# TensorE's order of work at the start of an iteration: strip A's third plane, high steps, ahead of its first plane's low steps

## The chip, the cores and the metric

The kernel runs on all 8 cores of one Trainium2 chip, one image of the batch on each core; the cores exchange nothing. The metric is the device time in microseconds of the slowest core. Three runs of the kernel before gave 901.89, 904.26 and 904.74 us, a median of 904.26 us.

## What is computed

One layer: a channel layer norm and relu of x, 25 iterations of a non-negative factorisation with a grouped 3x3 convolution (4 groups of 24 channels), then a layer norm, an MLP (96 to 384 to 96) and a residual. Nearly all of the time is in the 25 iterations:

```
def body(i, h):
    recon = conv_transpose2d(h, w, padding, groups)
    ratio = x / (recon + EPS)
    h = h * conv2d(ratio, w, padding, groups)
    h = h / (h.sum(axis=1, keepdims=True) + EPS)
    return h
```

## The kernel before

The 56 rows of the image are cut into two strips, A (7 row slots) and B (7 slots, 8 with the halo); each strip has 4 planes, one for each channel group. A slot holds 4 image rows on the 128 partitions. A plane of one strip is one PSUM bank: 128 x 392 or 128 x 448 elements.

An iteration (the loop at L569 on TensorE) is: the transposed convolution of the 8 planes (L462, float16), the ratio (ScalarE takes a logarithm and an exponential of the result as a first reciprocal, L705 and L711; VectorE refines it, L951 and L957; GpSimd multiplies it by x, L392), the convolution of the 8 planes (L503, float32), the product with h (VectorE, L966), the sum over channels (L400, L403, L512, L519, L523) and the division by it (L979, L980, L983).

The transposed convolution takes h as a high part and a low part, both float16. For each plane there are nine steps of two 64-column matmuls that run side by side, one reads `h_odd`, the other `h_even`. `transposed_high` issues the first six steps, which read the high part; `transposed_low` issues the last three, which read the low part, and signals `recon_done`. In the loop the planes' parts are issued in an order that is written out by hand; each engine works through its own list in order.

How the parts become ready, for strip A at the end of an iteration: VectorE normalises plane g (L983). ScalarE writes the high part of `h_even` (L731). `h_odd` is the same data moved by one slot in partitions: for planes 0 and 3 ScalarE makes that copy (L737, L741), for planes 1 and 2 VectorE does (L989, L993). GpSimd computes the low part (L408), and SyncE moves it to `h_odd` by two DMAs for each group of planes (L316, L317). The groups of strip A are plane 0, planes 1 and 2 together, and plane 3. `transposed_low` waits for both DMAs of its group.

ScalarE's list at the start of an iteration is: the logarithm for B's channel sum, high part and copies of plane A3, high part of B0, `recon_log` of A0 (which waits for `recon_done`), high parts of B1, B2 and B3, the exponential of A0, then the planes A1, A2, B0 and on. Later it copies B's ratios (L720, L721), for which `conv` of strip B waits.

The PSUM bank of plane 2 of strip A also holds the channel sum of strip A, which VectorE reads until it has normalised plane A3; its copy of plane A2 (L993), for which `transposed_high` of A2 waits, stands behind that in its list.

Of the kernel before, what the change touches and what calls it, by code (L numbers as in the profile page):

```python
# [36 lines left out]
A, B = range(STRIPS)  # L37
# [13 lines left out]
def build_nnmf_block(nc, x_shifted, x_phases, w_taps, ln_params, w1, b1, w2, b2, out):  # L51
# [17 lines left out]
    with ExitStack() as ctx:  # L69
# [207 lines left out]
        def shifted_by_dve(it, s, g):  # L277

            planes = [n for n in range(GROUPS) if s == B or n not in BY_ACT]
            return it * len(planes) + planes.index(g) + 1  # L280

        def low_group(s, g):

            return next(group for group in LOW_GROUPS[s] if g in group)
# [154 lines left out]
        def _(pe):  # L439
# [14 lines left out]
            def transposed_steps(it, s, g, steps):  # L454

                a, e = R_CUT[s], R_CUT[s + 1]
                dst = recon_bank(s, g)
                for n in steps:
                    h_part, w_part, kx = TRANSPOSED_STEPS[n]
                    col = 1 + 2 - kx  # L460
                    for tile, src in ((0, h_odd), (64, h_even)):
                        last = pe.matmul(dst[tile:tile + 64], wt_t[:, w_part, g, kx, :, :]  # L462
                                         .rearrange("p a b -> p (a b)"),
                                         src[:, g, h_part, a:e, col:col + W],
                                         start=n == 0, stop=n == len(TRANSPOSED_STEPS) - 1, skip_group_check=True)
                return last

            def transposed_high(it, s, g):
                if it > 0 and s == A and g in BY_ACT:
                    pe.wait_ge(hi_by_act, (it - 1) * len(BY_ACT) + BY_ACT.index(g) + 1)  # L470
                elif it > 0:
                    pe.wait_ge(hi_by_dve[s], shifted_by_dve(it - 1, s, g))
                transposed_steps(it, s, g, range(0, HIGH_STEPS))

            def transposed_low(it, s, g):
                if it > 0:
                    pe.wait_ge(lo_shifted[s][low_group(s, g)[0]], it * SHIFT_DMA)
                transposed_steps(it, s, g, range(HIGH_STEPS, len(TRANSPOSED_STEPS))).then_inc(recon_done[s], 1)

            def transposed_first(s, g):  # L480

                a, e = R_CUT[s], R_CUT[s + 1]
                for n in range(HIGH_STEPS):
                    _, w_part, kx = TRANSPOSED_STEPS[n]
                    col = 1 + 2 - kx
                    for tile, src in ((0, h_odd), (64, h_even)):
                        last = pe.matmul(recon_bank(s, g)[tile:tile + 64], wt_t[:, w_part, g, kx, :, :]
                                         .rearrange("p a b -> p (a b)"),
                                         src[:, g, 0, a:e, col:col + W],
                                         start=n == 0, stop=n == HIGH_STEPS - 1, skip_group_check=True)  # L490
                last.then_inc(recon_done[s], 1)

            def conv(it, s, g, between=None):
                pe.wait_ge(r_by_act, nth(it, g))
                if s == A:
                    pe.wait_ge(r_by_dma[g], (it + 1) * SHIFT_DMA)
                a, e = H_CUT[s], H_CUT[s + 1]
                dst = conv_bank(s, g)
                for kx in range(3):
                    if kx == 2 and between:  # L500
                        between()
                    for tile, src in ((0, r_even), (64, r_odd)):
                        last = pe.matmul(dst[tile:tile + 64], wt_c[:, g, kx, :, :].rearrange("p a b -> p (a b)"),  # L503
                                         src[:, g, a:e, kx:kx + W],
                                         start=kx == 0, stop=kx == 2, skip_group_check=True)
                last.then_inc(conv_done[s], 1)

            def channel_total(it):

                pe.wait_ge(total_done, it + 1)  # L510
                for tile in (0, 64):
                    last = pe.matmul(channel_bank(A)[tile:tile + 64], negones[:, tile:tile + 64], usum[:, h_slots(A), :],  # L512
                                     start=True, stop=True, skip_group_check=True)
                last.then_inc(chan_done[A], 1)

            def channel_sum(it, s):
                pe.wait_ge(part_done[s], (it + 1) * 2)
                for tile in (0, 64):
                    pe.matmul(channel_bank(s)[tile:tile + 64], negones[:, tile:tile + 64], usum[:, h_slots(s), :],  # L519
                              start=True, stop=False, skip_group_check=True)  # L520
                pe.wait_ge(u_ready[s], nth(it, GROUPS - 1))
                for tile in (0, 64):
                    last = pe.matmul(channel_bank(s)[tile:tile + 64], negones[:, tile:tile + 64],  # L523
                                     h_plane(s, GROUPS - 1), start=False, stop=True, skip_group_check=True)
                last.then_inc(chan_done[s], 1)
# [5 lines left out]
            def y_mean(s):  # L531
                ones_sum(sum_bank(s, h_size(s)), [h_plane(s, g) for g in range(GROUPS)],
                         before_each=lambda g: pe.wait_ge(y_ready, s * GROUPS + g + 1)).then_inc(y_mean_done, 1)
# [35 lines left out]
            for it in range(N_ITER):  # L569
                if it > 0:  # L570
                    channel_sum(it - 1, B)
                    transposed_high(it, A, 0)
                    transposed_high(it, A, 1)
                    transposed_low(it, A, 0)
                    transposed_high(it, A, 2)
                    transposed_high(it, A, 3)
                    transposed_low(it, A, 1)
                    transposed_low(it, A, 2)
                    transposed_low(it, A, 3)
                    for g in range(GROUPS):  # L580
                        transposed_high(it, B, g)
                        transposed_low(it, B, g)
                conv(it, B, 0)
                if it == 0:
                    pe.wait_ge(x_inverted[A], 1)
                    transposed_first(A, 3)
                conv(it, A, 0)
                if it == 0:
                    pe.wait_ge(x_inverted[B], 1)
                    transposed_first(B, 3)  # L590
                for g in range(1, GROUPS):
                    conv(it, A, g)
                conv(it, B, 1, between=lambda: channel_total(it))
                conv(it, B, 2)
                if it == LAST:
                    y_mean(A)
                conv(it, B, 3)
# [548 lines left out]
```

## Time and profile before

| | |
|---|---|
| median of three runs | 904.26 us |
| the profiled execution | 902.85 us |
| its span on the slowest core (core 7) | 900.4 us |
| spans of the 8 cores | 893.6 to 900.4 us |
| TensorE matmul busy | 863.2 us, 96% |
| VectorE, ScalarE, GpSimd busy | 680.5, 562.1, 493.6 us |
| granted TensorE clock, mean of a core | 0.988 to 0.994 of full |

The profile is that of core 7 where nothing else is said. Times of the timeline count from the start of the span. An iteration is named by the number `it` of the loop; iteration 5 begins its transposed convolution at 192.84 us, iteration 12 at 416.66 us.

### The profile page before, as it was taken

The numbers are of one execution on the slowest core, as the hardware profiler recorded it, in microseconds if no ns is written. First come the engines' busy times: TensorE is split into PE (matmuls) and PEld (weight loads), VectorE is DVE, ScalarE is ACT, GpSimd is POOL, SyncE is SP. The second block draws the span as 40 slices with busy tenths as digits, with TensorE's granted clock in tenths as the row PEclk, the third lists the DMA queues.
The fourth block names the chain that finished last, engine by engine and source line by source line (L and its number), as shares of the span: only waits on it lengthen the run. The fifth ranks groups of instructions, "written<-read, shape, count | busy, mean of one in ns | idle before, by whom it ended". The sixth has DMA issues, their size and how long they took to land.

```text
span 900.4 us, 17119 instructions; the slowest of 8 cores (893.6 to 900.4 us)
## 1 busy us (share of the span) xinstructions
PE 863.2 (96%) x6566; PEld 421.1 (47%) x6566; DVE 680.5 (76%) x1321; ACT 562.1 (62%) x1061; POOL 493.6 (55%) x521
## 2 busy tenths in 40 slices
PE   9899999999999999999999999999999999999678
PEld 5434544544554454454455455445445544544234
DVE  5977877977887797787788779779778877977631
ACT  2756756856766675685576567568567756855252
POOL 4346655756665575565666567557566656754000
PEclk9999999999999999999999999999999999999799
DMA  4032212311311221131121122123112212211242
GB/s 117 16 100 66 57 41 51 74 35 40 74 48 45 55 65 39 45 74 39 38 71 48 44 57 60 40 49 74 39 41 69 53 39 57 65 39 45 74 153 77
DMA packets 58001, 52.11 MB, mean 58 GB/s; under 512 B 15456, under 2 KB 57536, under 8 KB 57792
## 3 DMA queue, kind: packets, MB, share of 16 engines
q1 hardware_dynamic: 51696, 48.67, 21.3%
q10 hardware_dynamic: 6224, 2.36, 1.1%
q8 instruction: 51, 0.84, 0.4%
q14 instruction: 30, 0.25, 0.1%
HBM read 6.63 MB, written 4.42 MB: 12 GB/s over the span
## 4 chain that ended last, share of the span: by engine, by line
PE 71%; DVE 11%; DMA 6%; ACT 5%; POOL 4%; issue 2%; SPq 1%; DVEq 0%; POOLq 0%
PE ps L503 35%; PE ps L462 27%; DMA h_odd<-h_even 4%; PE ps L448 3%; DVE h L983 3%; PE ps L512 2%; DVE h L966 2%; POOL h_even L408 2%; DVE ps L980 1%; POOL usum L403 1%; DVE ps L979 1%; POOL xseed L392 1%; PE ps L632 1%; PE ps L617 1%; DVE h_odd L993 1%
## 5 line engine op out<-in xcount | busy, mean ns | idle before, releaser
L503 PE MATMUL ps<-r_even,wt_c 128*64 128x392 f32 x1200 | 406.9, 494 | 5.0 <-ACT r_odd L721 3.9
L503 PE MATMUL ps<-r_odd,wt_c 128*64 128x392 f32 x1200 | 407.0, 494 | 0.0
L462 PE MATMUL ps<-h_odd,wt_t 128*64 128x392 f16 (+1 forms) x1728 | 322.8, 344 | 8.6 <-DMA h_odd<-h_even 8.4
L462 PE MATMUL ps<-h_even,wt_t 128*64 128x392 f16 (+1 forms) x1728 | 322.8, 344 | 0.0
L503 PEld LDWEIGHTS ps<-r_even,wt_c 128*64 128x64 f32 x1200 | 161.1, 136 | 217.3 <-issue 195.3
L392 POOL TENSOR_TENSOR xseed<-xn,seed 128x448 f32<-128x448 f32 (+1 forms) x200 | 214.1, 1087 | 74.8 <-ACT seed L711 62.1
L462 PEld LDWEIGHTS ps<-h_odd,wt_t 128*64 128x64 f16 x1728 | 185.2, 109 | 139.7 <-DMA h_odd<-h_even 22.3
L408 POOL TENSOR_TENSOR h_even<-h,h_even 128x392 f16<-128x392 f32 x192 | 167.8, 889 | 62.3 <-ACT h_even L731 61.7
L966 DVE SCALAR_TENSOR_TENSOR h<-ps,h 128x392 f32<-128x392 f32 x192 | 106.0, 562 | 107.4 <-PE ps L503 107.1
L462 PEld LDWEIGHTS ps<-h_even,wt_t 128*64 128x64 f16 x1728 | 185.2, 109 | 1.2
L503 PEld LDWEIGHTS ps<-r_odd,wt_c 128*64 128x64 f32 x1200 | 161.1, 136 | 11.0 <-issue 11.0
L957 DVE SCALAR_TENSOR_TENSOR r_even<-ps,xseed 128x392 f32<-128x392 f32 (+1 forms) x200 | 117.0, 595 | 34.8 <-POOL xseed L392 31.5
L400 POOL TENSOR_TENSOR usum<-h 128x392 f32<-128x392 f32 x50 | 51.0, 1020 | 140.4 <-DVE h L966 133.8
L731 ACT ACTIVATE h_even<-h 128x392 f16<-128x392 f32 x192 | 95.9, 524 | 44.7 <-DVE h L983 43.8
L650 ACT ACTIVATE norm<-ps,guard 128x392 f32<-128x392 f32 (+1 forms) x56 | 33.0, 589 | 140.7 <-PE ps L512 120.9
L705 ACT ACTIVATE seed<-ps,guard 128x448 f32<-128x448 f32 (+1 forms) x200 | 118.2, 600 | 2.3
L951 DVE SCALAR_TENSOR_TENSOR ps<-ps,seed 128x392 f32<-128x392 f32 (+1 forms) x200 | 114.5, 595 | 1.8 <-ACT seed L711 1.0
L711 ACT ACTIVATE seed<-seed 128x448 f32<-128x448 f32 (+1 forms) x200 | 107.7, 550 | 4.8
L983 DVE SCALAR_TENSOR_TENSOR h<-h,ps 128x392 f32<-128x392 f32 x200 | 105.3, 558 | 3.2
L993 DVE COPY h_odd<-h_even 64x392 f16<-64x392 f16 x144 | 80.5, 559 | 1.9
L720 ACT ACTIVATE r_odd<-r_even 64x392 f32<-64x392 f32 x100 | 52.9, 529 | 40.8 <-DVE r_even L957 39.6
L403 POOL TENSOR_TENSOR usum<-usum,h 128x392 f32<-128x392 f32 x50 | 50.8, 1016 | 48.0 <-DVE h L966 46.1
(84 smaller groups left out, 590.1 us busy)
## 6 DMA issues: line engine op xcount, KB each, us to landing
h_odd<-h_even SPq DMA_DIRECT2D x288, 52.5 KB, 2.0
r_odd<-r_even SPq DMA_DIRECT2D x100, 101.5 KB, 2.1
r_odd<-r_even SPq DMA_DIRECT2D x100, 87.0 KB, 2.2
h_odd<-h_even SPq DMA_DIRECT2D x48, 105.0 KB, 2.3
x_res<-in_x_phases_dram SPq DMA_DIRECT2D x1, 1568.0 KB, 9.0
y_scratch<-h SPq DMA_DIRECT2D x2, 784.0 KB, 7.9
n_scratch<-xn SPq DMA_DIRECT2D x2, 784.0 KB, 5.5
m_n<-n_scratch SPq DMA_DIRECT2D x8, 147.0 KB
```

The lines of the kernel that those rows point to most:

```text
L392: pool.tensor_tensor(seed_plane(xseed, g, s), xn_plane(s, g), seed_plane(seed, g, s), ALU.mult)\
L408: pool.tensor_tensor(low, h_plane(s, g), high, ALU.subtract).then_inc(lo_ready[s], 1)
L462: last = pe.matmul(dst[tile:tile + 64], wt_t[:, w_part, g, kx, :, :] .rearrange("p a b -> p (a b)"), src[:, g, h_part, a:e, col:col + W], ...
L503: last = pe.matmul(dst[tile:tile + 64], wt_c[:, g, kx, :, :].rearrange("p a b -> p (a b)"), src[:, g, a:e, kx:kx + W], start=kx == 0, stop ...
L705: act.activation(seed_plane(seed, g, s), recon_bank(s, g), ACT.Ln, bias=guard[:, eps:eps + 1], scale=-1.0).then_inc(recon_logged[s], 1)
L711: act.activation(dst, dst, ACT.Exp, scale=-1.0).then_inc(seed_ready[s], 1)
L731: act.activation(h_even[:, g, 0, h_slots(s), 2:2 + W], h_plane(s, g), ACT.Copy)\
L951: dve.scalar_tensor_tensor(prod, prod, -eps, seed_plane(seed, g, s), ALU.add, ALU.mult)\
L957: dve.scalar_tensor_tensor(r_even[:, g, r_slots(s), 1:1 + W], recon_bank(s, g), 2.0, seed_plane(xseed, g, s), ALU.add, ALU.mult).then_inc( ...
L966: dve.scalar_tensor_tensor(h_plane(s, g), conv_bank(s, g), -1.0 / W_SCALE, h_plane(s, g), ALU.mult, ALU.mult).then_inc(u_ready[s], 1)
L983: dve.scalar_tensor_tensor(h_plane(s, g), h_plane(s, g), H_SCALE, channel_bank(s), ALU.mult, ALU.mult).then_inc(h_ready[s], 1)
L993: dve.tensor_copy(h_odd[0:64, g, 0, a + 1:e + 1, 2:2 + W], h_even[64:128, g, 0, a:e, 2:2 + W])\
```

## The change

On TensorE, in every iteration but the first, `transposed_high(it, A, 2)` moves from behind `transposed_low(it, A, 0)` to ahead of it. The same instructions are issued with the same waits; no other engine's list changes.

```diff
                     channel_sum(it - 1, B)
                     transposed_high(it, A, 0)
                     transposed_high(it, A, 1)
+                    transposed_high(it, A, 2)
                     transposed_low(it, A, 0)
-                    transposed_high(it, A, 2)
                     transposed_high(it, A, 3)
                     transposed_low(it, A, 1)
```

## Rows read from the trace of the kernel before

**Rows 1.** The page: span, busy time, DMA queues, costly groups, DMA issues.

```profile
span 900.4 us, 17119 instructions; the slowest of 8 cores (893.6 to 900.4 us)
...
PE 863.2 (96%) x6566; PEld 421.1 (47%) x6566; DVE 680.5 (76%) x1321; ACT 562.1 (62%) x1061; POOL 493.6 (55%) x521
...
q8 instruction: 51, 0.84, 0.4%
...
L462 PE MATMUL ps<-h_odd,wt_t 128*64 128x392 f16 (+1 forms) x1728 | 322.8, 344 | 8.6 <-DMA h_odd<-h_even 8.4
...
h_odd<-h_even SPq DMA_DIRECT2D x288, 52.5 KB, 2.0
```

**Rows 2.** The cores' spans and granted clocks.

```profile
core 2: 899.5 us, clock 0.988
...
core 4: 900.3 us, clock 0.989
...
core 7: 900.4 us, clock 0.991
```

**Rows 3.** TensorE's waits, 287 to 610 us: total us, times, longest us.

```profile
PE ps L462 <- DMA h_odd<-h_even: 6.6, 10, 0.9
PE ps L512 <- DVE usum L973: 0.4, 1, 0.4
```

**Rows 4.** TensorE's timeline, start of B's channel sum before iterations 5, 8, 18.

```profile
191.47 0.88 PE L519 MATMUL ps<-usum,negones 128*64 128x392 f32 x4
...
286.47 0.88 PE L519 MATMUL ps<-usum,negones 128*64 128x392 f32 x4
...
609.01 0.55 PE L519 MATMUL ps<-usum,negones 128*64 128x392 f32 x2
```

**Rows 5.** Core 2: the same before iterations 8, 18, and its waits between.

```profile
285.55 0.88 PE L519 MATMUL ps<-usum,negones 128*64 128x392 f32 x4
...
606.28 0.88 PE L519 MATMUL ps<-usum,negones 128*64 128x392 f32 x4
...
PE ps L462 <- DMA h_odd<-h_even: 4.4, 10, 0.8
```

**Rows 6.** TensorE's timeline, iteration 5: high A0, low A0, first convolution.

```profile
192.84 0.34 PE L462 MATMUL ps<-h_odd,wt_t 128*64 128x392 f16 x1
...
194.88 0.34 PE L462 MATMUL ps<-h_odd,wt_t 128*64 128x392 f16 x1
...
195.22 0.33 PE L462 MATMUL ps<-h_odd,wt_t 128*64 128x392 f16 x1
...
206.15 0.54 PE L503 MATMUL ps<-r_even,wt_c 128*64 128x392 f32 x1
```

**Rows 7.** TensorE's timeline, iteration 12: high A0, end of high A1, low A0.

```profile
416.66 0.34 PE L462 MATMUL ps<-h_odd,wt_t 128*64 128x392 f16 x1
...
418.53 0.33 PE L462 MATMUL ps<-h_even,wt_t 128*64 128x392 f16 x1
419.74 0.36 PE L462 MATMUL ps<-h_odd,wt_t 128*64 128x392 f16 x1 [0.88 <-DMA h_odd<-h_even]
```

**Rows 8.** The chain that ended last, in iteration 12: start, us, what.

```profile
416.61 3.09 DMA h_odd<-h_even
```

**Rows 9.** DMA queues, 416 to 421 us (iteration 12).

```profile
q8 instruction: 1, 0.02, 1.2%
```

**Rows 10.** VectorE's timeline, iteration 5: end of the copy of A2.

```profile
194.14 0.27 DVE L993 COPY h_odd<-h_even 64x392 f16<-64x392 f16 x1
```

**Rows 11.** ScalarE's timeline, iteration 5.

```profile
196.69 0.57 ACT L705 ACTIVATE seed<-ps,guard 128x392 f32<-128x392 f32 x1
197.16 0.94 ACT L731 ACTIVATE h_even<-h 128x392 f16<-128x392 f32 x2
199.40 0.53 ACT L731 ACTIVATE h_even<-h 128x392 f16<-128x392 f32 x1 [1.30 <-DVE h L983]
...
205.51 0.58 ACT L721 ACTIVATE r_odd<-r_even 64x448 f32<-64x448 f32 x1
```

**Rows 12.** Iteration 11, ScalarE's timeline: the logarithm of A0.

```profile
388.05 0.59 ACT L705 ACTIVATE seed<-ps,guard 128x392 f32<-128x392 f32 x1
```

**Rows 13.** Iteration 11, TensorE's timeline: low A0, its first and third step.

```profile
387.31 0.36 PE L462 MATMUL ps<-h_odd,wt_t 128*64 128x392 f16 x1 [0.95 <-DMA h_odd<-h_even]
...
387.67 0.33 PE L462 MATMUL ps<-h_odd,wt_t 128*64 128x392 f16 x1
```

## The prediction

> **What bounds the kernel now.** I read the page first. TensorE is busy for 863.2 of 900.4 us [rows 1], and no other engine comes near. So the time is TensorE's list of work and the places where it stops. The list is not changed in length, so only stops can be won. The group at L462 names them: 8.6 us of idle time, nearly all ended by the DMAs that fill `h_odd` with the low parts [rows 1]. That sum is the ceiling of the whole idea: 8.6 of 900, a little under 1%.
>
> The waits by stretch say where these stops are. Between 287 and 610 us, which is the ten iterations 8 to 17, there are ten of them, one in each iteration, 6.6 us in all and none over 0.9 [rows 3]. TensorE's timeline of iteration 12 shows one: high A0 begins at 416.66, the last step of high A1 begins at 418.53, and the first step of low A0 only at 419.74 [rows 7]. The chain that ended last says what it waited for: the second DMA of plane A0, issued at 416.61 and landed 3.09 us later, at 419.70 [rows 8]. In iteration 5 there is no stop: low A0 begins 2.04 us after high A0 [rows 6], which is just twelve steps of 0.17 us, while in iteration 12 it is 3.08 us after. One step is therefore 0.17 us, and the stop of iteration 12 costs 3.08 - 2.04 = 1.04 us of TensorE's issue.
>
> Why the same DMA takes 2.0 us as the median of 288 [rows 1] and 3.09 here: the DMA queues of 416 to 421 us hold one packet of the queue that carries instructions [rows 9]. That queue has 51 packets with 0.84 MB on the page, 16.5 KB each [rows 1], about two for each iteration. I take it that such a packet falls beside the transfer of A0 in iterations 8 to 17 and elsewhere in the others. The place of a packet should follow from how far TensorE is in its list, and up to high A1 the changed list is the old one. So I expect the late DMA to stay late, in the same ten iterations.
>
> A rule of the Trainium skill speaks against there being anything to win. By its page "DMA: Bandwidth & Descriptors" (section "Host↔Device path (trn2)") a transfer costs a fixed 2.0 us or so plus its bytes over 436 GB/s, which makes an estimate of 2.12 us for 52.5 KB. By that rule the DMA issued at 416.61 would land at 418.73, TensorE would hardly stop, and the gain would be nil. The 2.0 us of the median agree with it; the 3.09 us of iteration 12 do not [rows 1, 8]. Its page "Runtime: NRT & Kernel Launch" (section "Instruction fetch mechanics") has instructions fetched in blocks of 16 KiB over a DMA queue of the engine's own, at a cost that is mostly hidden. The size agrees with the 16.5 KB; whether the cost is hidden is what the stop of iteration 12 puts in doubt.
>
> **The change, part by part.**
>
> *Removed: the stop before low A0.* Six steps of high A2 now stand there, 6 x 0.17 = 1.02 us. The DMA landed up to 1.1 us after the stream could have used it: 1.04 in iteration 12, and in iteration 11, which has core 7's longest stop of this kind, 0.95 by the profile's own count, which leaves out about 0.17 us of the last step's modelled end [rows 13], so 1.12. The 1.02 us cover all of the first but for 0.02 and leave 0.10 of the second. So the stop goes.
>
> *What is late next.* Not all of it arrives at the end of the iteration. I measure what the stops cost by whole iterations, from one channel sum of B to the next: 191.47 to 286.47 us is three iterations without the stop, 31.67 us each; 286.47 to 609.01 is the ten with it, 322.54 us [rows 4]. Ten quiet ones would be 316.7, so the ten cost 5.9 us more. Of these 0.4 are one stop at L512 that has VectorE's sum as its releaser and nothing to do with the change [rows 3]. That leaves 5.5 us on core 7. It is less than ten stops of 0.83 us (6.6 by the waits, plus 0.17 each), since a quiet iteration has small waits of its own: its first convolution at L503 begins at 206.15, only 0.06 us after ScalarE's copy of the ratio ended at 205.51 + 0.58 = 206.09 [rows 6, 11]. This is the next wait: TensorE cannot reach the convolution earlier than 13.3 us after high A0. The changed kernel should sit on that floor in iterations 8 to 17, as iterations 5 to 7 do.
>
> *Moved forward: high A2, by three steps, 0.51 us.* It waits for VectorE's copy of A2, which ends at 194.14 + 0.27 = 194.41; the new place of high A2 begins at 194.88 [rows 6, 10]. The copy is 0.47 us ahead; a hand-over from ScalarE to TensorE took at most 0.06 just above. No new wait: 0 us. Its bank is free by then, since VectorE's last read of the channel sum stands ahead of that copy. If the cover went, each 0.1 us would cost 24 x 0.1 = 2.4 us.
>
> *Moved back: low A0, by six steps, and with it `recon_done`.* In the 14 iterations without the stop plane A0 is finished 1.02 us later than now. Who waits is ScalarE: the logarithm of A0 stands ahead of the high parts of B1, B2 and B3 in its list, and GpSimd, VectorE and SyncE work on those. In iteration 5 the third step of low A0 begins at 195.22, and the logarithm at 196.69, 3.85 us after high A0 [rows 6, 11]. In iteration 11 the third step begins at 387.67 and the logarithm at 388.05, so the logarithm can follow 0.38 us behind [rows 12, 13]. In the changed kernel the third step of iteration 5 would begin at 195.22 + 1.02 = 196.24, and the logarithm could begin at 196.62, 0.07 us before ScalarE gets to it at all. So nothing moves. Were it late, the idle 1.30 us ahead of the high part of B3 [rows 11] lie behind it as a second cover. Iteration 11 has run this way already, with low A0 at the place that it will have. The cost is 0 us; the bounds are 0 and, with no cover at all, 1.02 us in each of 14 iterations.
>
> *DMAs and other queues.* None is moved past another. The low parts of the other planes stand where they stood: high A3 and low A1 begin after the same number of steps as before.
>
> **The sum.** Core 7: 900.4 - 5.5 = 894.9 us. The metric is the slowest core, and the others gain less or more. Core 2 has only 4.4 us of these stops; its ten iterations took 606.28 - 285.55 = 320.73 us, 4.1 over ten quiet ones, 3.7 without a 0.4 like that of core 7 [rows 4, 5]. It stands at 899.5 [rows 2] and would come to 895.8, the new slowest; core 4, at 900.3 [rows 2], should gain about as much as core 7. The slowest span falls from 900.4 to 895.8, by 4.6 us. Around the span lie 902.85 - 900.4 = 2.45 us. The profiled execution would be 898.3. It lay 1.4 us under the median of 904.26; the same 4.6 us off the median give 899.7 us, which is what I predict.
>
> **The rivals.**
>
> *A. The stop only moves (no change).* If the transfer of A0 is late because of something in time and not in TensorE's list, or if another low part or the copy of the ratio becomes late by as much, TensorE stops at low A1, low B0 or L503 instead. For it: the floor at L503 leaves 0.06 us, and all these DMAs are issued by SyncE one after the other. Against it: in iterations 5 to 7 everything behind low A0 runs at its early time with no such stop. It gives 904.3; half of it, 902.
>
> *B. ScalarE's list stalls (slower).* The place is the logarithm of A0, whose slack is 0.07 us. It decides only once the slip passes the second cover, 1.30 us of idle time. The slip would have to be over 1.37 us, where I have none; should that second cover not serve at all, and the handing-over be a full step block late, 14 x (1.02 - 0.07) = 13.3 us would come on and the gain of the ten others stay: 904.26 - 4.6 + 13.3 = 913 us. Against it speak iterations 11 and 12, which run that way.
>
> *C. The ten stops are an accident of this execution.* With the A0 transfer landing at the median of 2.0 us after issue there is no stop and nothing to win. Against it: ten in ten iterations, on core 2 as on core 7 [rows 3, 5]. It gives 904.3. This is also what the fixed cost on the page "DMA: Bandwidth & Descriptors" of the Trainium skill (section "Host↔Device path (trn2)") would make of it.
>
> **How the numbers follow.** The forecast as worked out has 0.80, A 0.10, C 0.06, B 0.04. The range of the forecast: from 904.26 - 5.5, all that core 7 has, less a spread of runs of about 1.5 downward (901.89 to 904.74), 897.3; upward to where half of the stop moves (A), 902.3. The other cases have 0.20 together, so the range ends there. A measurement can tell about 0.3%, 2.7 us, from no change. Faster by more than that: 0.80. Within: A and C and a little, 0.16. Slower: 0.04.
>
> **What would show it.** In the profile after: no stops at L462 with the DMA as releaser in iterations 8 to 17, or stops under 0.15 us; channel sums of B 31.67 us apart there, as in 5 to 7; the DMA of A0 in iteration 12 still near 3 us with one instruction packet beside it; the logarithm of A0 still 3.85 us behind high A0 in all iterations; the first convolution 13.3 us behind it. Iterations 18 to 24 unchanged. Wrong, if the landing of A0 moves with the list, if the logarithm starts later than 3.9 us in quiet iterations and the high part of B3 with it, or if the stops stand at another line.

## The result, and the profile after

Over twelve runs of each the changed kernel takes 899.98 us, the kernel before 903.94 us, 3.96 us less. The ratio is 0.9957, with a 95% interval of 0.9945 to 0.9970. All ratios here are of the runs without a die at a lower granted clock, which takes some per cent more time; of the versions with high A3 as the only cover, with the two planes in front and the logarithm moved, and with GpSimd's short low parts there are two such runs each. The prediction was 899.7 us with a range of 897.3 to 902.3, and faster by over 0.3% with a chance of 0.80; both held. One step under it did not, and the experiments below are mostly about that step.

The page of the changed kernel, the lines that answer to rows 1 (core 6 is its slowest), and its spans:

```profile
span 896.0 us, 17119 instructions; the slowest of 8 cores (893.7 to 896.0 us)
...
PE 864.7 (96%) x6566; PEld 422.1 (47%) x6566; DVE 679.8 (76%) x1321; ACT 560.8 (63%) x1061; POOL 493.5 (55%) x521
...
q8 instruction: 51, 0.84, 0.4%
...
L462 PE MATMUL ps<-h_odd,wt_t 128*64 128x392 f16 (+1 forms) x1728 | 323.3, 345 | 2.6 <-DMA h_odd<-h_even 2.6
```

The idle time that the DMAs into `h_odd` end has fallen from 8.4 us to 2.6, on the slowest core of each. The profiled execution took 897.83 us, its slowest span 896.0, where 898.3 and 895.8 were expected.

TensorE's waits from 284 to 606 us on core 7, iterations 8 to 17, which answer to rows 3 (total us, times, longest us), and after them the start of B's channel sum before iterations 8 and 18 on the same core, which answers to rows 4:

```profile
PE ps L503 <- ACT r_odd L721: 1.0, 1, 1.0
PE ps L512 <- DVE usum L973: 0.4, 1, 0.4
PE ps L462 <- DVE h_odd L993: 0.2, 1, 0.2
```

```profile
287.04 0.55 PE L519 MATMUL ps<-usum,negones 128*64 128x392 f32 x2
...
605.54 0.55 PE L519 MATMUL ps<-usum,negones 128*64 128x392 f32 x2
```

On this core no DMA of a low part stands among these waits any more; there were ten stops and 6.6 us. On the other cores four stops are left at low A0, 0.06 to 0.27 us each. The stop of 0.4 us at L512 has stayed, as foretold. But the ten iterations take 605.54 - 287.04 = 318.50 us, 4.0 less than the 322.54 of before and not 5.5 less, and there are two waits that the kernel before did not have here. On core 2, where 3.7 were expected, the ten iterations take 318.78 us, 1.95 less than 320.73. Over all eight cores the mean went from 321.98 to 319.06 us, 2.9 us, where ten quiet iterations and the 0.4 us at L512 would have given 4.9.

The missing 2 us sit in single iterations. The channel sums of B before iterations 12, 13 and 14 on core 7:

```profile
414.05 0.55 PE L519 MATMUL ps<-usum,negones 128*64 128x392 f32 x2
...
445.71 0.55 PE L519 MATMUL ps<-usum,negones 128*64 128x392 f32 x2
...
478.91 0.55 PE L519 MATMUL ps<-usum,negones 128*64 128x392 f32 x2
```

Iteration 12 takes 31.66 us, a quiet one. Iteration 13 takes 33.20. There are nine such iterations of 33.2 to 33.4 us on the eight cores (core 6 has none), and none in the kernel before. Nine times 1.5 us over eight cores is 1.7 us for a core. Most of the rest are seven small stops at the low parts behind low A0, 0.03 to 0.59 us each and 1.9 us together on the eight cores; the kernel before has one there, of 0.14 us.

In iteration 13 the DMA of A0 was so late that the six steps of high A2 did not cover it: the third step of low A0 began 3.63 us after high A0 instead of 3.39. TensorE's and ScalarE's timelines of that iteration, which begins at 447.08, ScalarE's of iteration 12, which begins at 415.42, then GpSimd's of iteration 13 and of iteration 12:

```profile
447.08 0.34 PE L462 MATMUL ps<-h_odd,wt_t 128*64 128x392 f16 x1
...
450.71 0.33 PE L462 MATMUL ps<-h_odd,wt_t 128*64 128x392 f16 x1
```

```profile
451.09 0.59 ACT L705 ACTIVATE seed<-ps,guard 128x392 f32<-128x392 f32 x1
451.58 0.94 ACT L731 ACTIVATE h_even<-h 128x392 f16<-128x392 f32 x2
453.02 0.53 ACT L731 ACTIVATE h_even<-h 128x392 f16<-128x392 f32 x1 [0.51 <-DVE h L983]
```

```profile
419.26 0.57 ACT L705 ACTIVATE seed<-ps,guard 128x392 f32<-128x392 f32 x1
```

```profile
451.10 0.88 POOL L408 TENSOR_TENSOR h_even<-h,h_even 128x392 f16<-128x392 f32 x1 [1.27 <-ACT h_even L731]
452.17 2.67 POOL L408 TENSOR_TENSOR h_even<-h,h_even 128x392 f16<-128x392 f32 x3 [0.20 <-ACT h_even L731]
```

```profile
419.44 2.62 POOL L408 TENSOR_TENSOR h_even<-h,h_even 128x392 f16<-128x392 f32 x3 [1.28 <-ACT h_even L731]
```

The logarithm of A0 is at 3.85 us after high A0 in iteration 12, as in the kernel before, and at 4.01 in iteration 13: ScalarE waited 0.16 us. The high parts behind it slipped by as much, and GpSimd, which works without a break through B0 to B2 in a quiet iteration, had a hole of 0.20 us ahead of B1. VectorE's timeline in the two iterations shows what the hole did. First iteration 12:

```profile
420.46 0.89 DVE L993 COPY h_odd<-h_even 64x392 f16<-64x392 f16 x1
421.37 0.56 DVE L983 SCALAR_TENSOR_TENSOR h<-h,ps 128x392 f32<-128x392 f32 x1
421.97 0.27 DVE L989 COPY h_odd<-h_even 64x392 f16<-64x392 f16 x1
422.25 0.27 DVE L993 COPY h_odd<-h_even 64x392 f16<-64x392 f16 x1
...
424.77 0.27 DVE L989 COPY h_odd<-h_even 64x392 f16<-64x392 f16 x1
425.06 0.27 DVE L993 COPY h_odd<-h_even 64x392 f16<-64x392 f16 x1
425.36 0.57 DVE L957 SCALAR_TENSOR_TENSOR r_even<-ps,xseed 128x392 f32<-128x392 f32 x1
```

Then iteration 13:

```profile
452.12 0.27 DVE L993 COPY h_odd<-h_even 64x392 f16<-64x392 f16 x1
452.42 0.56 DVE L983 SCALAR_TENSOR_TENSOR h<-h,ps 128x392 f32<-128x392 f32 x1
453.02 0.27 DVE L989 COPY h_odd<-h_even 64x392 f16<-64x392 f16 x1
453.30 0.83 DVE L993 COPY h_odd<-h_even 64x392 f16<-64x392 f16 x1
454.16 0.81 DVE L989 COPY h_odd<-h_even 64x392 f16<-64x392 f16 x1
454.99 0.97 DVE L993 COPY h_odd<-h_even 64x392 f16<-64x392 f16 x1
...
457.06 0.91 DVE L989 COPY h_odd<-h_even 64x392 f16<-64x392 f16 x1
457.98 0.97 DVE L993 COPY h_odd<-h_even 64x392 f16<-64x392 f16 x1
458.98 0.57 DVE L957 SCALAR_TENSOR_TENSOR r_even<-ps,xseed 128x392 f32<-128x392 f32 x1
```

The same copy takes 0.27 us or 0.8 to 0.97. In iteration 13 the copy of B0 falls into GpSimd's hole and is done 0.62 us early. VectorE then runs ahead, so that its next copies lie beside GpSimd's low parts and no longer in the gap behind them, and each takes as long as GpSimd's instruction beside it. That costs 0.6 us. Later the copies of B3, the last two in each view, fall beside GpSimd's product for plane B0 (L392), which begins at 456.70, and take 0.91 and 0.97 us in place of 0.27 each: another 1.3 us. The ratio of A0 comes 458.98 - 447.08 = 11.90 us after high A0; in iteration 12 it comes at 9.94 (425.36 - 415.42). ScalarE's copy of the first ratio of B is late with it, and TensorE stops before the convolution, which is the 1.0 us at L503 above. A slip of 0.16 us has become 1.5 us.

The same rows give the point at which it tips. VectorE comes to the second copy of B0 5.04 us after high A0 in both iterations (420.46 and 452.12). In iteration 13 GpSimd began the low part of B1 1.08 us behind the logarithm (451.09 and 452.17). So a logarithm later than about 3.96 us lets VectorE's copy go first. In the changed kernel the copy takes 0.99 to 1.00 us behind the four logarithms at 3.95 and 0.27 or 0.28 behind the nine at 3.96 or later.

### The profile page after: what moved, and what is told of

Read it like the earlier page. It is cut to its first block, busy times and chain, and to the rows that moved or that the text cites. A ratio compares the mean times of both kernels' runs of the same rounds, so it can differ in the third digit from the quotient of the medians.

```text
span 896.0 us, 17119 instructions; the slowest of 8 cores (893.7 to 896.0 us)
## 1 busy us (share of the span) xinstructions
PE 864.7 (96%) x6566; PEld 422.1 (47%) x6566; DVE 679.8 (76%) x1321; ACT 560.8 (63%) x1061; POOL 493.5 (55%) x521
## 4 chain that ended last, share of the span: by engine, by line
PE 73%; DVE 10%; ACT 6%; DMA 5%; POOL 3%; issue 2%; SPq 1%; DVEq 0%; POOLq 0%
PE ps L503 38%; PE ps L462 24%; PE ps L448 3%; DVE h L983 3%; PE ps L512 2%; DMA h_odd<-h_even 2%; POOL xseed L392 2%; PE ps L519 1%; DVE h_odd L993 1%; ACT h_even L731 1%; POOL h_even L408 1%; DMA r_odd<-r_even 1%; DVE ps L980 1%; DVE ps L979 1%; PE ps L632 1%
## 5 line engine op out<-in xcount | busy, mean ns | idle before, releaser
L503 PE MATMUL ps<-r_even,wt_c 128*64 128x392 f32 x1200 | 407.8, 495 | 4.9 <-ACT r_odd L721 3.9
L503 PE MATMUL ps<-r_odd,wt_c 128*64 128x392 f32 x1200 | 407.9, 495 | 0.0
L503 PEld LDWEIGHTS ps<-r_even,wt_c 128*64 128x64 f32 x1200 | 160.2, 136 | 226.4 <-issue 198.4
L392 POOL TENSOR_TENSOR xseed<-xn,seed 128x448 f32<-128x448 f32 (+1 forms) x200 | 214.1, 1086 | 74.0 <-ACT seed L711 61.2
L462 PEld LDWEIGHTS ps<-h_odd,wt_t 128*64 128x64 f16 x1728 | 185.3, 109 | 133.3 <-DMA h_odd<-h_even 16.5
L503 PEld LDWEIGHTS ps<-r_odd,wt_c 128*64 128x64 f32 x1200 | 160.2, 136 | 3.3 <-issue 3.3
## 6 DMA issues: line engine op xcount, KB each, us to landing
h_odd<-h_even SPq DMA_DIRECT2D x288, 52.5 KB, 2.0
```

The lines of the kernel that those rows point to most:

```text
L392: pool.tensor_tensor(seed_plane(xseed, g, s), xn_plane(s, g), seed_plane(seed, g, s), ALU.mult)\
```

## The experiments

Each is compared with the kernel before on its own chip. Where an edit adds a line, line numbers behind it are one higher.

**The logarithm of A0 behind the high parts of B1 and B2, on the changed kernel.**

```diff
                     high_part(it - 1, B, 0)
-                    recon_log(it, A, 0)
                     high_part(it - 1, B, 1)
                     high_part(it - 1, B, 2)
+                    recon_log(it, A, 0)
                     high_part(it - 1, B, 3)
```

> The changed kernel, and on ScalarE the logarithm of plane A0 stands behind the high parts of B1 and B2 instead of ahead of them. In the profile of the changed kernel some iterations take 33.2 us instead of 31.67; in each of them low A0 still waited 0.16 us or more for its DMA and the logarithm of A0 came 3.96 us or later after high A0 instead of 3.85. Theory: the 1.5 us come from ScalarE's slip of 0.1 to 0.2 us, which moves GpSimd's low part of B1 and through it the copies of VectorE. Then no iteration of 33.2 us is left, whatever low A0 waits, and the time falls by one or two such iterations on the slowest core: 897 to 899 us beside 900 for the changed kernel. Rival: the 1.5 us come from the late DMA itself or from chance: such iterations stay, 900 us.

Ratio 0.9931 (0.9914 to 0.9948). No core has an iteration over 33 us. The DMA was as late as ever: low A0 still had stops of up to 0.34 us, in one iteration or another of most cores. The mean of iterations 8 to 17 over the cores is 316.55 us, which is ten of its quiet iterations of 31.60 us and the 0.4 at L512. On its slowest core, the channel sums before iterations 8 and 18:

```profile
286.18 0.88 PE L519 MATMUL ps<-usum,negones 128*64 128x392 f32 x4
...
602.60 0.55 PE L519 MATMUL ps<-usum,negones 128*64 128x392 f32 x2
```

316.42 us. So the late DMA by itself costs nothing now, and the 1.5 us came through ScalarE's list. That quiet iterations take 31.60 us instead of 31.67 was not expected; why they do was not followed up.

**The same edit without the change**, on the kernel before.

```diff
                     high_part(it - 1, B, 0)
-                    recon_log(it, A, 0)
                     high_part(it - 1, B, 1)
                     high_part(it - 1, B, 2)
+                    recon_log(it, A, 0)
```

> The kernel before with the logarithm of A0 behind the high parts of B1 and B2 on ScalarE, as in the experiment that did this to the changed kernel (ratio 0.993 to the kernel before, quiet iterations 31.60 instead of 31.67 us). Theory: the stops at low A0 stay in iterations 8 to 17, and all that this edit brings by itself is the shorter quiet iteration, 24 times 0.07, 1.6 us: ratio 0.998. The rest of its gain on the changed kernel, some 1 to 2 us, was the late logarithm that the change brought. Rival: the edit is worth as much without the change: ratio 0.995.

Ratio 0.9994 (0.9984 to 1.0003): nothing that can be told from no change. The 1.6 us that were expected of the shorter quiet iteration, ratio 0.998, lie just outside the interval. TensorE's waits in iterations 8 to 17 on its slowest core:

```profile
PE ps L462 <- DMA h_odd<-h_even: 4.7, 9, 0.8
```

The stops are there. So the edit is worth next to nothing by itself, and some 2.4 us on the changed kernel, by the ratios 0.9957 and 0.9931: the change covers the DMA, and this edit keeps what the cover leaves over from being multiplied.

**High A3 ahead of low A0 too**, on the changed kernel, with the logarithm in its old place.

```diff
                     transposed_high(it, A, 2)
-                    transposed_low(it, A, 0)
                     transposed_high(it, A, 3)
+                    transposed_low(it, A, 0)
```

> The changed kernel with the high steps of A3 ahead of low A0 too. Low A0 comes another 1.01 us later, 4.04 us after high A0, and the logarithm of A0 at about 4.8 instead of 3.85 in every iteration. The prediction held that 1.30 us of idle time on ScalarE cover such a slip: then 898 to 900 us, with no stop at low A0 at all. Rival: each slip over 0.1 us costs about 1.5 us through GpSimd and VectorE: 24 times, up to 936 us.

Ratio 1.0362 (1.0337 to 1.0387), 935.17 us. The channel sums before iterations 5 and 6 on its slowest core, and TensorE's longest waits over the whole span (total us, times, longest us):

```profile
196.61 0.55 PE L519 MATMUL ps<-usum,negones 128*64 128x392 f32 x2
...
229.96 0.55 PE L519 MATMUL ps<-usum,negones 128*64 128x392 f32 x2
```

```profile
PE ps L503 <- ACT r_odd L721: 26.1, 26, 2.1
...
PE ps L462 <- DVE h_odd L993: 5.8, 23, 0.3
```

This iteration takes 33.35 us, and the median of all of them on the eight cores is 33.36. This is the rival B of the prediction, in all iterations at once, though low A0 never waits for its DMA on any core. The 1.30 us of idle time on ScalarE, which I had taken as a cover, cover nothing. GpSimd's product for A0 and VectorE's ratio of A0, which takes it, in iteration 6, which begins at 231.33:

```profile
239.73 1.02 POOL L392 TENSOR_TENSOR xseed<-xn,seed 128x392 f32<-128x392 f32 x1
```

```profile
243.39 0.57 DVE L957 SCALAR_TENSOR_TENSOR r_even<-ps,xseed 128x392 f32<-128x392 f32 x1
```

The product is there 2.64 us before the ratio begins, so GpSimd's own list is not what the ratio waits for; VectorE's second copy of B3 ends at 243.36, just before it.

**The same with the logarithm behind B1 and B2.**

```diff
                     high_part(it - 1, B, 0)
-                    recon_log(it, A, 0)
                     high_part(it - 1, B, 1)
                     high_part(it - 1, B, 2)
+                    recon_log(it, A, 0)
```

> High A2 and high A3 ahead of low A0, and the logarithm of A0 behind the high parts of B1 and B2 on ScalarE. Low A0 is done about 4.7 us after high A0, about when ScalarE now comes to the logarithm, 4.79. Theory: with nothing of the B planes queued behind a late logarithm the slip costs nothing, and no low A0 waits: as good as the changed kernel with that edit, ratio 0.992 to 0.994. Rival: a late plane A0 costs by itself, whatever stands behind it on ScalarE: slower than the changed kernel, ratio over 1.

Ratio 0.9920 (0.9890 to 0.9951), and quiet iterations of 31.60 us. The logarithm begins 4.79 us after high A0 in this version, and just there in the one of 935 us; only what is queued behind it differs, and that is worth 0.044 of the time, 40 us.

**Whose time it is.** The version of 33.35 us, with GpSimd's low parts of strip B cut short: from iteration 1 on it computes one slot of a plane's seven (392 elements, 56 a slot; the expectation says eight) and leaves out the other six.

```diff
                 pool.wait_ge(hi_ready[s], nth(it, g))
-                pool.tensor_tensor(low, h_plane(s, g), high, ALU.subtract).then_inc(lo_ready[s], 1)
+                n = h_size(s) if s == A or it == 0 else 1
+                pool.tensor_tensor(low[:, 0:n], h_plane(s, g)[:, 0:n], high[:, 0:n], ALU.subtract).then_inc(lo_ready[s], 1)
```

> The kernel with high A2 and high A3 ahead of low A0, which takes 33.35 us for an iteration, but from iteration 1 on GpSimd computes the low part of strip B's planes on one slot of eight, so that its four instructions there are short; the rest of those low parts is left as it was. In the 33.35 us iterations VectorE's copies for B0 to B3 take 0.8 to 1.0 us each where they lie beside an instruction of GpSimd, and 0.27 where they don't. Theory: that overlap is where the time goes. Then the copies of B0 to B2 take 0.27 us, the ratio of A0 comes at 10 us or earlier instead of 12.06 after high A0, and an iteration takes 31.6 us: 893 to 896 us. Rival: the late high parts of B1 to B3 on ScalarE delay the B planes by themselves: iterations stay near 33.3 us, 930 us or more.

894.31 us, ratio 0.9912 (0.9879 to 0.9945). ScalarE's list and its late high parts are as in the version of 935 us. VectorE's copies there, and then here (busy us, mean ns of one):

```profile
L993 DVE COPY h_odd<-h_even 64x392 f16<-64x392 f16 x144 | 99.2, 689 | 1.9
L989 DVE COPY h_odd<-h_even 64x392 f16<-64x392 f16 x144 | 82.6, 574 | 4.5
```

```profile
L994 DVE COPY h_odd<-h_even 64x392 f16<-64x392 f16 x144 | 57.2, 397 | 1.9
L990 DVE COPY h_odd<-h_even 64x392 f16<-64x392 f16 x144 | 41.7, 290 | 11.2 <-ACT h_even L732 7.4
```

In the kernel before they are 559 and 342 ns, in the 31.60 us version with both planes in front 549 and 342. An iteration takes 31.4 us, and the iteration follows these means. Shortening GpSimd's instructions has shortened VectorE's, so GpSimd's instructions hold VectorE's copies up. This is what the Trainium skill states on its page "SBUF — State Buffer" (section "Who interferes with whom"): a VectorE copy in a two-port mode and a GpSimd instruction need the same pair of ports, and the one that issues second is blocked until the first is done. The 0.27 us of a copy alone and the 0.8 to 0.97 beside GpSimd agree with it, and so does the tipping point, where the copy that begins first takes 0.27 us; the mode of a copy is in no row here.

**High A3 as the cover instead of high A2**, on the kernel before.

```diff
                     transposed_high(it, A, 1)
-                    transposed_low(it, A, 0)
-                    transposed_high(it, A, 2)
                     transposed_high(it, A, 3)
+                    transposed_low(it, A, 0)
+                    transposed_high(it, A, 2)
                     transposed_low(it, A, 1)
```

> The kernel before with the high steps of plane A3, instead of those of A2, moved ahead of low A0. ScalarE's copy of A3 ends 2.88 us after high A0 begins, and the steps would begin at 2.04. If a cover must be ready in time, TensorE stops 0.87 us there in all 24 iterations; some 0.27 of each are won back behind it, so iterations take 32.3 us, 14 us more in all, 5.5 less for the old stops: 912 us. Low A0 is then 1.9 us later than in a quiet iteration; if a late logarithm on ScalarE costs up to 1.5 us each time at the convolution of B0, 925 us or more. If any six steps do as cover: 900 us.

Ratio 1.0521 (1.0490 to 1.0552), 949.55 us. TensorE's waits:

```profile
PE ps L503 <- ACT r_odd L721: 27.5, 26, 2.1
PE ps L462 <- ACT h_odd L741: 17.5, 24, 0.7
```

The first guess, 912 us, was far too low, and "925 or more" was right only in its direction. The copy of A3 was waited for in all 24 iterations, as worked out; on top of it ScalarE slipped by 0.84 us in each. An iteration takes 33.9 us. Not any six steps can be the cover: they must be ready, and they must leave low A0 early enough for ScalarE.

**Why the DMA is late: 24 more instructions ahead of the loop**, on the kernel before.

```diff
             x_sum(B)
+            warm(6)
             pe.wait_ge(wt_high_by_pool, len(POOL_BLOCKS))
```

> The kernel before, with six more small matmuls ahead of the iterations on TensorE, 24 more instructions in its list; they stand where TensorE waits for the weights anyway. In the kernel before, the stop at low A0 is in iterations 8 to 17 on all cores, and the packet of the instruction queue wanders by one place of the iteration every few iterations. Theory: the place of the packet follows TensorE's list. 24 instructions more put it six iterations later: stops at low A0 in iterations 14 to 23 and none in 8 to 13. The time stays near 904 or falls by up to 2 us, since the stops at low A1 of iterations 18 to 24 fall off the end. Rival: the transfers are late by the time at which they run or by the other cores: the stops stay in 8 to 17, 904 us.

Ratio 0.9985 (0.9973 to 0.9996). TensorE's waits on its slowest core, first from 285 to 476 us (iterations 8 to 13), then from 476 to 798 us (iterations 14 to 23):

```profile
PE ps L512 <- DVE usum L974: 0.4, 1, 0.4
```

```profile
PE ps L462 <- DMA h_odd<-h_even: 6.6, 10, 1.0
```

All eight cores have their ten large stops in iterations 14 to 23 and none in 8 to 13. The late DMAs moved by six iterations with 24 instructions of TensorE's list, so they belong to a place in that list, and neither to a moment in time nor to other cores. The DMA records of the instruction queue (q8) name the place: in both kernels, on every core, one of its packets begins between 0.5 us before and 1.2 us after high A0 in each of the iterations 8 to 17 and in none of the others; here it does so in 14 to 23 and in none of the others. A packet takes 0.9 to 1.5 us. The stop at L512 did not move; it has another cause. The small gain fits the stops at low A1, which were in iterations 18 to 24 and are pushed off the end: by as much as low A1 begins later than in a quiet iteration, they were 0.9 to 3.7 us on a core before and are 0.5 at most now.

**The same on the changed kernel.**

```diff
             x_sum(B)
+            warm(6)
             pe.wait_ge(wt_high_by_pool, len(POOL_BLOCKS))
```

> The changed kernel with the same 24 more instructions at TensorE's head. Theory: the ten late DMAs of A0 move to iterations 14 to 23, where the change still covers them, and the stops at low A1 (1.3 to 3.1 us on a core) and at the ratio's copy in iterations 20 to 23 are largely gone: 896 to 898 us beside 900. Rival, the packet's place does not follow the list: 900 us.

Ratio 0.9950 (0.9934 to 0.9967), 898.87 us. In its profile iterations 8 to 17 are together 1.7 us shorter than in the changed kernel, as mean of the cores, but 18 to 23 only 0.5 us: five of the six slips of 1.5 us that the cores now have stand there. The expected 2 to 4 us did not come: against the 0.9957 of the change itself the gain is not clear. The late DMAs did move; that the time would follow was too simple.

**Both, and all.** The logarithm behind B1 and B2 and the 24 instructions, on the changed kernel:

```diff
+            warm(6)
...
-                    recon_log(it, A, 0)
                     high_part(it - 1, B, 1)
                     high_part(it - 1, B, 2)
+                    recon_log(it, A, 0)
```

> Both together: the changed kernel with the 24 more instructions at TensorE's head and the logarithm of A0 behind the high parts of B1 and B2 on ScalarE. If both theories hold, the gains add, 894 to 897 us; if neither does, 900 us.

Ratio 0.9912 (0.9896 to 0.9929), 894.35 us, which beats both kernels, by the ratios about 4 us faster than the changed one and 1.7 us faster than the logarithm's move alone, there with intervals that overlap. Without slips the shift does pay, iterations 18 to 23 being 1.2 us shorter than with the logarithm's move alone.

With high A3 in front as well:

```diff
+            warm(6)
...
-                    recon_log(it, A, 0)
                     high_part(it - 1, B, 1)
                     high_part(it - 1, B, 2)
+                    recon_log(it, A, 0)
...
-                    transposed_low(it, A, 0)
                     transposed_high(it, A, 3)
+                    transposed_low(it, A, 0)
```

> High A2 and high A3 ahead of low A0, the logarithm of A0 behind the high parts of B1 and B2, and 24 more instructions at TensorE's head. It has all that gained singly. If the stops that are left at low A0 beside the changed order (0.1 to 0.8 us on a core) count, it is under the version without high A3 in front (ratio 0.9912): 0.989 to 0.991. If they are absorbed behind, the same 0.991.

Ratio 0.9926 (0.9900 to 0.9952). It is not better than the version without high A3 in front. What was left at low A0 was absorbed behind it already, and the ten or so iterations around it are the same 31.6 us in both.

## Why the prediction was right, and where it was not

*The stop and its cover.* Right but for the last tenths. The ten waits of rows 3 are gone, high A2 was ready at its new place on every core, and the forward move cost nothing. Where the cover was too short, low A0 still stopped for 0.20 us on core 5 and 0.27 on core 0, over the 0.15 that the prediction allowed.

*The late DMA stays late, in the same iterations.* Right: on all cores in the changed kernel it lands 2.2 to 3.5 us after high A0 in iterations 8 to 17 and 1.9 to 2.0 in 1 to 7. The argument from TensorE's list was only argued in the prediction; the 24 instructions show it, and the packets stand beside that transfer in all ten iterations on all cores. With it rival C falls. The rule of the fixed cost, which the prediction and its rival C take from the Trainium skill, stands on the page "DMA: Bandwidth & Descriptors" in the section "Anatomy of one DMA — SWDGE (gpsimd) path", fitted for transfers that GpSimd issues; these are issued by SyncE. The 1.9 to 2.0 us of the iterations 1 to 7 agree with it, the 2.2 to 3.5 us of the ten do not.

*The size of the ten iterations.* Too large. The term was 5.5 us on core 7 and 3.7 on core 2; it measured 4.0 and 1.95. On average 4.9 were to be had and 2.9 came.

*The step that failed* is "Moved back: low A0, by six steps", and in it two sentences. One says that the idle 1.30 us on ScalarE lie behind a late logarithm "as a second cover". The other takes iteration 11 as a run of the case at no cost. The first cover, 0.07 us of slack, was as computed: in quiet iterations the logarithm stays at 3.85. But rival B was priced with a threshold of 1.37 us, and the profile of the changed kernel shows one near 0.1: the nine logarithms at 3.96 us or later cost 1.5 us or more each, while those at 3.95 us cost 0.1. Idle time of the waiting engine was the wrong thing to look at. What the high parts feed is a pattern in time between GpSimd and VectorE, and its slack is that 0.1 us. Iteration 11 of core 7 could not tell: its logarithm was at 3.90 us, under the threshold. Six iterations of the kernel before, on cores 0, 1, 3 and 6, had it at 3.95 to 4.20, and they took 32.56 to 32.82 us. Core 3, iteration 11, TensorE's, ScalarE's and VectorE's timelines:

```profile
382.08 0.34 PE L462 MATMUL ps<-h_odd,wt_t 128*64 128x392 f16 x1
...
385.54 0.36 PE L462 MATMUL ps<-h_odd,wt_t 128*64 128x392 f16 x1 [1.25 <-DMA h_odd<-h_even]
```

```profile
386.28 0.59 ACT L705 ACTIVATE seed<-ps,guard 128x392 f32<-128x392 f32 x1 [0.26 <-PE ps L462]
```

```profile
392.15 0.27 DVE L989 COPY h_odd<-h_even 64x392 f16<-64x392 f16 x1
392.44 0.27 DVE L993 COPY h_odd<-h_even 64x392 f16<-64x392 f16 x1
```

The logarithm is at 4.20, and the copies of B0 to B2 collide as they do in iteration 13 of the changed kernel. But the whole of TensorE's stream is late with low A0 here, so GpSimd's product for B0 begins only 10.84 us after high A0 instead of 9.62, and the copies of B3, at 10.07 and 10.36, take 0.27 us each. The kernel before pays for the stop and not for the second collision. A late logarithm with TensorE's stream on time is what only the changed kernel has.

*What the cover leaves over.* I called the left 0.10 us of iteration 11 harmless. It is, up to there; where a DMA left low A0 0.16 us or more to wait, it was not. And 1.12 us was the longest stop of core 7 alone. In the same trace core 3's in iteration 11 was 385.54 - 382.08 - 2.04 = 1.42 us, 0.40 over the cover, and core 1's in iteration 17 was 1.29.

*The metric.* The forecast of 4.6 us beside 4.0 measured is closer than its terms, and that is in part luck. The slowest span fell by 4.4 us in the two profiles, while the ten iterations became shorter by 1.5 us (core 4) to 5.3 (core 6), 2.9 on average. Core 4, which was to gain in them about as much as core 7, gained those 1.5, yet its span fell by 6.0 us, from 900.3 to 894.3. The rest lies in stretches that the change leaves as they are, and its cause was not followed up. Iterations 18 to 23 are unchanged, as foretold: 191.56 us before and 191.58 after, as mean of the cores.

*Rival A* did not come as described: what moved to other low parts are the seven small stops, 0.2 us for a core. Yet the wait at L503 that it names is where the failed step was paid.

## What to carry to other kernels

When work is moved back, look past the engine that waits for it: follow what is queued behind the wait to the engines that it feeds, and ask whether their instructions hold each other up when their order in time shifts. Before a signal is made later, take what does not depend on it out from behind its wait; here that turned 3.6% slower into 0.8% faster. A transfer that is late in a fixed run of iterations is best tested by moving the instruction list a little, which shows whether the list or the moment in time decides.

## What the runs showed of the hardware

One 16.5 KB packet of the queue that carries TensorE's instructions, next to a transfer of 52.5 KB, makes it 0.3 to 1.5 us later, in ten iterations out of ten on all eight cores. With 24 more instructions in TensorE's list the iterations that are hit are six further on. A float16 copy of 64 x 392 on VectorE takes 0.27 us, and up to 1.0 where it overlaps an instruction of GpSimd; a copy that runs early can thereby make the whole engine late: 0.62 us early became 1.96 us late for the ratio. The Trainium skill says of instruction blocks that their cost is mostly hidden (page "Runtime: NRT & Kernel Launch", section "Instruction fetch mechanics"); here iterations 5 and 6, whose two packets each fall elsewhere, take 31.67 us all the same, so there it is hidden, and in the ten iterations it is paid by the other transfer.
